# Two adapter layers on eight cores: the loads of the first half of the tokens issued by two engines in turn

### What does this kernel compute?

```python
# x: (8, 512, 2048) float32; one adapter of each layer is chosen for each batch
def _L0_cond_ref(x, A, B, adapter_ids):              # rank 16
    Bx = jnp.einsum('bni,bri->bnr', x, B[adapter_ids])
    return jnp.einsum('bnr,bor->bno', Bx, A[adapter_ids]) * 1.0
def _L1_cond_ref(x, weight, bias, lora_a_weights, lora_b_weights, scaling_factors, adapter_id):
    base = jnp.einsum('bsi,oi->bso', x, weight) + bias          # 2048 x 2048
    low = jnp.einsum('bsi,bri->bsr', x, lora_a_weights[adapter_id])
    delta = jnp.einsum('bsr,bor->bso', low, lora_b_weights[adapter_id])
    return base + scaling_factors[adapter_id][:, None, None] * delta
x = x + _L0_cond_ref(x, L0_cond_A, L0_cond_B, itok_B_4_50)
x = x + _L1_cond_ref(x, L1_cond_weight, ..., itok_B_1_7)
```

### What does the change do?

ScalarE issues the loads 1, 3, 5 and 7 of the first half as the first instructions of its program; SyncE issues the loads 0, 2, 4 and 6, and goes on to the second copy of the ids and the weight chunks. Bytes, destinations and semaphores of each load stay as they are.

```diff
@@ -263,7 +263,7 @@
             sp.dma_start(ids[:].rearrange("p a b -> p (a b)"), ids_in).then_inc(ids_landed, 16)
-            for n in range(BATCHES):
+            for n in range(0, BATCHES, 2):
                 load_x(n)
             sp.dma_start(ids_up1[:].rearrange("p a b -> p (a b)"), ids_in[HALF:P]).then_inc(ids_up1_landed, 16)
             load_raw(0)
@@ -371,6 +371,8 @@
+            for n in range(1, BATCHES, 2):
+                act.dma_start(x_raw[:, 2 * n:2 * n + 2, 0:H], x_t[:, 2 * n:2 * n + 2, 0:H]).then_inc(x_landed[n], 16)
             act.wait_ge(warm_set, 1)
             nc.scalar.copy(warm[:, 1:2], warm[:, 0:1])
             act.wait_ge(ba0_landed, 16)
```

### Where does the old version spend its time?

The page is one execution under the profiler, slowest core; times in us unless marked ns, Lnnn a source line. Parts: engine busy times, 40 slices in busy tenths (PEclk is TensorE's granted clock), DMA queues, the critical chain, the costliest instruction groups (busy, mean ns, idle before and its releaser), DMA issues. The chain is left out here.

```text
span 236.8 us, 3663 instructions; the slowest of 8 cores (234.3 to 236.8 us)
## 1 busy us (share of the span) xinstructions
PE 199.9 (84%) x1515; PEld 193.4 (82%) x1515; DVE 169.2 (71%) x184; ACT 87.1 (37%) x101; POOL 24.3 (10%) x35
## 2 busy tenths in 40 slices
PE   7049867999999967800998999999999999999995
PEld 4047757899999956700997999999999999999995
DVE  5204388792299755999999998979959879697111
ACT  2023264853456355333534251513505216061000
POOL 7105100000002310000401021020010000100000
PEclk9999999999999997765799999999999999999999
DMA  5999525349248691003976195760843907301001
GB/s 134 239 240 358 151 101 170 97 142 252 98 119 233 194 255 48 0 0 102 289 197 233 44 232 178 189 227 22 240 163 99 319 29 264 137 25 44 22 25 44
DMA packets 16544, 35.25 MB, mean 149 GB/s; under 512 B 1968, under 2 KB 10160, under 8 KB 16400
## 3 DMA queue, kind: packets, MB, share of 16 engines
q1 hardware_dynamic: 16240, 33.58, 47.7%
q0 software_dynamic: 288, 1.44, 2.5%
HBM read 30.82 MB, written 4.19 MB: 148 GB/s over the span
## 5 line engine op out<-in xcount | busy, mean ns | idle before, releaser
L703 PE MATMUL bank<-xa,w_ops 128*128 128x256 f32 x160 | 47.9, 299 | 7.6 <-DVE w_ops L457 5.6
L705 PE MATMUL bank<-xa,w_ops 128*128 128x256 f32 x160 | 46.7, 292 | 0.0
L707 PE MATMUL bank<-xa,w_ops 128*128 128x256 f32 x160 | 46.7, 292 | 0.0
L703 PEld LDWEIGHTS bank<-xa,w_ops 128*128 128x128 f32 x160 | 32.1, 201 | 9.5 <-DVE w_ops L457 6.9
L703 PE MATMUL bank<-xs,ops_x 128*128 128x256 f32 x80 | 23.4, 293 | 13.3 <-DVE ops_x L517 13.3
L703 PE MATMUL bank<-xs,w_ops 128*128 128x256 f32 x112 | 31.8, 284 | 1.1 <-DVE stage L538 1.1
L707 PEld LDWEIGHTS bank<-xa,w_ops 128*128 128x128 f32 x160 | 32.1, 201 | 0.0
L705 PEld LDWEIGHTS bank<-xa,w_ops 128*128 128x128 f32 x160 | 32.1, 201 | 0.1
L707 PE MATMUL bank<-xs,w_ops 128*128 128x256 f32 x112 | 31.7, 283 | 0.0
L705 PE MATMUL bank<-xs,w_ops 128*128 128x256 f32 x112 | 31.7, 283 | 0.0
L457 DVE TENSOR_TENSOR w_ops<-w_raw,w_ops 128x1024 fp32r<-128x1024 f32 x16 | 19.6, 1237 | 13.6 <-ACT w_ops L312 13.5
(11 more groups left out here) (94 smaller groups left out, 432.0 us busy)
## 6 DMA issues: line engine op xcount, KB each, us to landing
quads<-w_t SPq DMA_DIRECT2D x32, 512.0 KB, 7.9
w_raw<-w_t SPq DMA_DIRECT2D x16, 512.0 KB, 4.5
x_raw<-x_t SPq DMA_DIRECT2D x16, 256.0 KB, 6.3
out_t<-stage SPq DMA_DIRECT2D x32, 128.0 KB, 2.9
ids<-ids_in SPq DMA_DIRECT2D x1, 4.5 KB, 1.6
adp<-ba_in,rows POOLq DMA_INDIRECT x1, 9.4
adp<-a_in,rows POOLq DMA_INDIRECT x1, 10.0
ids_up<-ids_in SPq DMA_DIRECT2D x1, 2.2 KB, 12.9
```

The costliest lines, as they stand in the source:

```text
L703: nc.tensor.matmul(bank_[:, 0:H], op[:, 0, k], x_op[:, k, 0:H], start=fresh and k == 0, stop=False, skip_group_check=not fresh)
L705: nc.tensor.matmul(bank_[:, 0:H], op[:, 0, k], x_op[:, k, H:TOK], start=False, stop=False, skip_group_check=not fresh)
L707: return nc.tensor.matmul(bank_[:, 0:H], op[:, 1, k], x_op[:, k, 0:H], start=False, stop=k == KQ - 1, skip_group_check=not fresh)
```

### What were the times without the change?

| | before |
|---|---|
| time, median of 3 runs | 239.22 us (238.72 to 239.36) |
| the profiled execution: its own time, and its span (core 2) | 238.55 us, 236.8 us |
| spans of cores 0 to 7 | 234.9, 234.3, 236.8, 236.2, 234.9, 236.0, 235.3, 236.5 us |
| busy share of the span: PE, DVE, ACT, POOL | 84%, 71%, 37%, 10% |
| DMA busy share and rate on core 2, 0 to 5, 5 to 10, 10 to 15 us | 0.52, 0.91, 1.05; 120, 218, 246 GB/s |
| issue of the two adp gathers on core 2 | 3.68 and 5.10 us |
| first half of x on core 2, from issue to landing | first load 3.9 us, the last two about 13 us |
| first two weight loads on core 2 | issued from 7.68 us, 12.5 us to landing |

### Did it help?

Slower: a run takes 0.65% more time than it did.

The kernel became slower: the ratio of the changed kernel to the one before is 1.0065, with a 95% interval of 1.0041 to 1.0089 (medians 241.3 and 239.4 us over 19 runs each). In a second comparison on another chip the same two kernels stood at 1.0036 (1.0009 to 1.0062). So the cost is 0.9 us in one comparison and 1.6 us in the other.

The account below looks back on a forecast made before the run. The second adapter gather's landing was taken to bound the down projection and, one for one, the kernel's end. Landing 1.0 us later gave 239.2 + 1.0 = 240.2 us, range 238.6 to 242.0.

Parts of the forecast that it names:

- the tokens are not waited for: Down projection: the last x loads, issued by 5 us and needing some 13 us, land well ahead of their own chunk.
- TensorE starts on the landing of the second adapter gather: Before the down projection on core 2: TensorE idles until the gather lands at 15.15 us, then begins the projection at 17.91.
- what happens there moves the end one for one: First 28 us: from the down projection's end, core 2 needs 208.8 us more and core 1 208.6.
- the issues end by about 3.5 us and the weight loads move up to about 5: Start: two engines finish the eight x issues before the first gather's at 3.68 us; weight loads move up from 7.7.
- the same bytes, issued sooner, stand in the gather's way: DMA engines, full from about 3 us: bytes only queue earlier, more ahead of or beside the gathers; at most 2.3 us.
- the engines fill about 0.5 us earlier: DMA engines at the start: a gain of about 0.5 us, set against the larger queue around the gathers.
- The size: Second adapter gather: taken to land 1.0 us later, giving 239.2 + 1.0 = 240.2 us.
- a bound of 2.3 us: Ahead of the gathers: two more x loads, 0.5 MB, cost at most 2.3 us at 218 GB/s.
- The sign taken from core 7: Core 7 issued x fastest, in 4.10 us, and got its gather latest, at 15.64 us; slower was given 0.50.
- the gather would still be issued at 3.68 us: First gather: its issue time was kept at 3.68 us, with the x issues out by about 3.5.
- the weight loads, which move up as well, stand beside the gather: DMA queues: weight loads issued at about 5 us in place of 7.7 were among the bytes ahead of or beside the gathers.
- The strongest way to the other side: Second gather: x traffic drains sooner, so it lands 1 us earlier, giving 238.2 us; faster was given 0.18.

### Why was the prediction right, and what it missed?

The main cause of the slower time: with two engines issuing, seven or eight of the x loads of the first half (2.1 MB in all) are out by the time GpSimd starts to issue the gather of the adapters, and all eight when that issue ends, where five and then six or seven were; the gather begins to move only after most of what is ahead of it, its data lands some 1.3 us later, and TensorE, which stands idle for it, starts its down projection that much later. With the ids alone at the start as before, the weight loads held back to 6.9 us on average (7.4 before), and nothing else left of the change but the earlier x loads, the kernel still took 1.0060 times the time before (1.0031 to 1.0089), about as much as the 1.0065 of the whole change.

The forecast was 240.2 us, 1.0 more than before. The median was 241.3, and the cost 1.6 us (0.65% of 239.4) in one comparison and 0.9 in the other. Step by step:

- That the tokens are not waited for, and that TensorE starts on the landing of the second adapter gather: right. It waited 10.9 us for that gather on core 2 after the change, for x not at all.
- That what happens there moves the end one for one: right for a gather that lands later. From the end of the down projection to the end of the kernel it takes 208.3 to 209.1 us on all sixteen cores, before and after. It does not hold for one that lands much earlier: with three x loads and the weight loads held behind the gather, its data was there 2.0 us earlier and the time was the same (1.0001, from 0.9980 to 1.0022). The next gather, the first weight chunk and ScalarE's order then came last, so that TensorE's next work started at 27.7 us (27.8 before), and the rest took 0.8 us longer than before. With that went the clock: on five of the eight cores the granted clock then read 0.50 for 6.8 us, and these needed 208.8 to 209.2 us for the rest; the one on which it did not fall needed 207.5.
- That the issues end by about 3.5 us and the weight loads move up to about 5: 3.9 and 5.2 us on average.
- That the same bytes, issued sooner, stand in the gather's way: right, and the step that decided. Its first packet moved 1.2 us later (9.68 us for 8.49), after 1.75 MB of plain loads in place of 1.29. That the engines fill about 0.5 us earlier was right too: by 5 us 0.76 MB had moved in place of 0.63.
- The size: between a bound of 2.3 us and that 0.5 us of gain, 1.0 was chosen, not worked out. The copy that waits for the gather came 1.29 us later, the end of the projection 0.96, because the projection happened to be 0.3 us shorter in the second profile, and the mean span grew by 1.1 us. How near 1.0 came to these is in part luck. The time is that of the slowest core, and the landing scatters from core to core: from 14.2 to 15.6 us before, and from 15.3 to 18.9 in the second profile of the changed kernel.
- The sign taken from core 7, said to have issued x fastest and got its gather latest: core 6 issued x a little faster, in 4.00 us, and its copy started at 15.35 us, 15.64 on core 7 and 14.91 on average. On both cores seven loads were out when the gather's issue ended, on the others six, and the first packets came at 9.0 us against 8.3. So the sign pointed the right way.
- That the gather would still be issued at 3.68 us: wrong, a step that the prediction took as given. The small load of the ids was alone at the start; now ScalarE issues 256 KB beside it, its data is used at 3.63 us on average in place of 2.54, and the gather goes out at 4.35. It was no large term: with ScalarE's loads held to 1.4 us, so that the ids were alone again and the gather went out at 3.76, the cost stayed at 1.0042. How much it adds to the cost was not resolved.
- That the weight loads, which move up as well, stand beside the gather: they do move up, from 7.4 us to 5.2 on average, but holding them back to 8.4 did not win the loss back (1.0042).
- The strongest way to the other side, that the x traffic drains sooner and lets the second gather land 1 us earlier: the traffic did drain sooner (the last x load on core 2 landed at 15.9 us for 17.9), but the gather did not land earlier on any core. Each core's copy started later than before, in both profiles of the changed kernel.

The Trainium skill, "DMA: Bandwidth & Descriptors", section "Issuing engines are not separate DMA queues", says that transfers issued by several engines end up on the same 16 DMA engines, and that issuing from more of them saves only the issue time. The trace agrees as far as it goes: the last issue of x ended 2.2 us sooner on core 2, and from 5 to 10 us, when the engines were nearly full either way (0.91 and 0.98 busy), they moved 218 and 238 GB/s. The same page, section "Queues, rings and completion order", says that each DMA engine takes turns between the queues that have work for it, packet by packet. Once the gather has begun, both queues move in the same two microseconds, 35 packets of q0 (the gather's queue) and 355 of q1 (SyncE's) on core 2 before; these counts do not tell whether in turns. Ahead of that no packet of the gather moved while the loads did: 4.8 us passed between the start of the gather's issue and its first packet in the kernel before, 5.7 with the earlier x loads and the issue at its old place, and 2.0 with none ahead. Whether its work already stood in its queue in that time is open.

### What carries over to other kernels?

A second issuing engine started the loads sooner here, by some 0.13 MB at 5 us; from then on the DMA engines were nearly full either way, and what changed was what stood ahead of what. Before loads are issued faster, look in the trace for the one small transfer that an engine waits for, and count the bytes that will have been issued and not yet moved when its own issue ends. Putting that transfer first pays only as far as the next wait: here the gain was gone after about 2 us, and holding everything else back made the kernel slower again (1.0041, from 1.0020 to 1.0061).

### What did the runs show of the hardware that was not expected?

- The gather of the adapters by the ids, issued at 3.7 us, moved its first packet at 5.7 us with nothing ahead, at 8.5 with five loads of 256 KB issued ahead and one or two more during its issue, and at 9.5 with seven or eight. What told its wait was how much was issued and not yet moved when its issue ended: the first packet came 0.9 us later with nothing unmoved, 1.1 with 0.50 MB, 3.7 with 1.11 MB (the kernel before, one queue of loads) and 4.6 with 1.52 MB (two queues of loads). At the first packet about four fifths of what had been issued by the end of the gather's issue had moved (1.3 of 1.6 MB before, 1.6 of 2.0 with only the earlier x loads left of the change). Whether that order is made where descriptors are written or in the DMA engines was not tried.
- A load of 4.5 KB took 1.6 us from issue to landing when it was alone for 0.45 us, and 3.6 us on core 2 when another queue issued 256 KB in the same moment. The scatter is large: on core 3 of the same profile it took 1.7 us.
- With no load ahead of the gather TensorE stood idle for 2.4 to 5.9 us between the down projection and its next matmuls, and on every core the granted clock read 0.50 for 6.8 to 10.2 us, from 25 to 28 us on. In the kernel before, idle there for 0.9 us, it read 0.50 for 3.4 us at most in the 40 us that follow. On core 0 six matmuls took 1.65 us at 0.50 and 0.98 at 1.00. That is part of why an earlier gather won nothing.
- The down projection's 32 matmuls took 8.5 to 10.1 us on different cores. On core 3 of the kernel before the granted clock was half (the level of 1.2 GHz) in their first part and full in the rest; the columns are the stretch and its length, the busy time of TensorE's matmuls and of its weight loads with the number of instructions, the granted clock, DMA share and GB/s:

```profile
22.00:23.00 1.00, 1.00 (x3) 0.75 (x3) 0.50 1.14 344
23.00:24.00 1.00, 1.00 (x6) 0.89 (x5) 1.00 1.04 244
```

On core 2 the same step in pace, from 4 to 6 in a microsecond, came at 24 us. The view prints 1.00 there for the whole projection, but the trace has no clock record of this core before 23.8 us, so the 1.00 ahead of that is not a reading. The pace ahead of the step is that of core 3 at 0.50. So a part of the spread between the cores comes from the moment of this step and not from the gather; what sets it was not tried.
